# Two tiles of the first count move from ScalarE to VectorE in a top-k attention kernel

## The chip, the cores and the metric

The kernel runs on one core of a Trainium2 chip. The metric is the time of one execution on the device, in microseconds (us); three executions of the kernel before are at hand, and one profiled execution. Engines: PE is TensorE, DVE is VectorE, ACT is ScalarE, POOL is GpSimd, SP is SyncE.

## What is computed

A layer norm, an attention that keeps for each query only the upper half of its scores, a residual, and a gated feed-forward part with a residual. The part that matters here is the selection:

```
x: (16, 1024, 256); 8 heads of 32
scores = q @ k.T / sqrt(32)                      # (16, 8, 1024, 1024)
threshold = top_k(scores, 512)[..., -1:]         # the 512th largest of each row
scores = where(scores < threshold, -1e9, scores)
out = softmax(scores) @ v
x = x + out @ Wo + bo
```

## The kernel before

The program has three parts: the projections, `attend`, and `finish`. `attend` holds the change. It handles 128 groups (16 batches x 8 heads). A group is 1024 queries x 1024 keys; its scores Z are eight tiles (t = 0..7) of 128 queries x 1024 keys in f32, and there are three buffers of Z.

The threshold of each row is found without sorting. A guess for the threshold comes from the first part of the kernel (`shift_in`). ACT counts how many scores of a row lie above it: `sign_out<-Z,tneg` writes Sign(Z - guess) and sums it into a column of `acc`. That is done three times for all eight tiles (first, second and third count: `first`, `second`, `third`, each 8 passes of 128x1024), and after the first and the second count POOL corrects the guess (`tneg`, by small operations on 128x8 tiles; `p1_ready` after the first correction, `p2_ready` after the second). After the third count POOL works out how far off each row still is (`e`, `miss`) and DVE looks whether any row is off too far (`bad_col`, `bad_row`, `bad_int`); if so, a branch on DVE counts exactly. Then POOL writes Y, the distances of the scores to the threshold, into a ring of four buffers (`distances`, operation `Y<-Z,y_scale,y_bias`), and DVE turns their bits (`turn_y`, `Y<-Y`) and takes the eight largest of each row (`rank`, MAX8, `cand<-Y`). From these DVE picks the one at the right place (`near`), POOL makes the threshold of it (`near_z`, `thr`), and DVE marks the scores below it (`drop`, `M<-Z,thr`). PE then computes the scores once more with the mark added (`distance(j)`, 16 half tiles into `ps_d`), ACT takes the exponential (`exponent(j)`, `PR<-ps_d`, 16 per group), and PE multiplies by v (`products`, into `ps_m`).

The work is pipelined over groups: iteration k computes the scores of group k+1 (PE `scores` into `ps_s`, DVE `evacuate`, `Z<-ps_s`) and its first count, the second and third count of group k, the distances and rankings of group k-1, and the drops, exponentials and products of group k-2. Each engine executes its own instruction list in order, written out by hand in the code below; semaphores connect the engines. Nothing else orders them. In one iteration the lists are:

- ACT: 8 passes of the second count with exponentials 0 to 3 among the last of them, 8 of the first count with exponentials 4 to 9, 8 of the third with exponentials 10 to 15, and one copy.
- DVE: drops 0 to 3, the look for bad rows, drops 4 to 7, evacuations 0 and 1, reading of the flag (L1181 ends it), evacuations 2 to 7 (with `turn_y(0)`, `turn_y(1)`, `rank(0)` among the last), then `turn_y` and `rank` alternating up to `rank(7)`, then `near`, and a small transpose.
- POOL: the look after the third count, the start of the next group (`tneg`, `hstep`), then from L832 on the constants of the distances, `distances` 0 to 3, the second correction, `distances` 4 and 5, the parts of the shift for PE (`aug`), `distances` 6 and 7, the first correction (L910 to L919), `near_z` and `thr`.
- PE: `scores` 0 and 1, `distance` 0 to 2, then `scores`, `distance` and `products` in turn.

`distances(n)` needs the ranking four tiles earlier, because the ring has four buffers.

Of the kernel before, what the change touches and what calls it, by code (L numbers as in the profile page):

```python
# [11 lines left out]
P = 128  # L12
# [549 lines left out]
def attend(nc, qs, ks, vs, shifts, att):  # L562

    ctx = ExitStack()
    with ctx:
# [33 lines left out]
        tneg = two(sb, "tneg", [P, T])  # L599
        sign_out = two(sb, "sign_out", [P, N], BF16)  # L600
        acc = [sb(f"acc{r}", [P, T]) for r in range(3)]

        move, square, far = sb("move", [P, T]), sb("square", [P, T]), sb("far", [P, T])
        safe, flip, den = sb("safe", [P, T]), sb("flip", [P, T]), sb("den", [P, T])
# [44 lines left out]
        s_done = sem("s_done")  # L649
        evac_done = sem("evac_done")  # L650
        counted = sem("counted")
        p0_ready = sem("p0_ready")
        p1_ready = sem("p1_ready")
        p2_ready = sem("p2_ready")
# [21 lines left out]
        AUGS = 4  # L676
        BLK = NB * T
        PAIRS = T
        CNT = 3 * T
        UNROLL = 6  # L680
        FIRST = 6

# [26 lines left out]


        def after_second(k):
            return CNT * k + 2 * T

        def after_first(k):
            return T if isinstance(k, int) and k < 0 else CNT * k + 3 * T

        def after_third(k):
            return CNT * k + (3 if isinstance(k, int) and k == GROUPS - 1 else 4) * T

        @block.sync  # L720
        def _(sp):
# [51 lines left out]
        def _(pool):  # L773
# [21 lines left out]
            def iteration(k, par, z, steady=False):  # L795
# [25 lines left out]
                if do_a:  # L821

                    pool.wait_ge(a_loaded[old], turn(k, par, 1, 16 * (LOADS + 1)) + 16 * (LOADS + 1))
                    pool.sem_inc(passed_pool, 1)
                    nc.gpsimd.tensor_scalar(tneg[old][:, :], shift_in[old][:, :], -1.0, None, ALU.mult)
                    nc.gpsimd.tensor_scalar(hstep[old][:, :], shift_in[old][:, :], 0.5 * SPACING, None, ALU.mult)
                    pool.drain().then_inc(p0_ready, 1)

# [77 lines left out]
                if do_a:  # L906

                    pool.wait_ge(counted, after_first(k))
                    pool.sem_inc(passed_pool, 1)
                    nc.gpsimd.tensor_tensor(move[:, :], acc[0][:, :], hstep[old][:, :], ALU.mult)  # L910
                    nc.gpsimd.tensor_tensor(square[:, :], acc[0][:, :], acc[0][:, :], ALU.mult)
                    nc.gpsimd.tensor_scalar(safe[:, :], acc[0][:, :], 0.0, None, ALU.is_equal)
                    pool.drain()
                    nc.gpsimd.tensor_scalar(far[:, :], square[:, :], 4 * GATE, None, ALU.is_gt)
                    nc.gpsimd.tensor_tensor(safe[:, :], safe[:, :], acc[0][:, :], ALU.add)
                    pool.drain()
                    nc.gpsimd.tensor_tensor(move[:, :], move[:, :], far[:, :], ALU.mult)
                    pool.drain()
                    nc.gpsimd.tensor_tensor(tneg[old][:, :], tneg[old][:, :], move[:, :], ALU.subtract)  # L919
                    pool.drain().then_inc(p1_ready, 1)  # L920
# [14 lines left out]
        def _(act):  # L935
            def iteration(k, par, z, steady=False):
# [12 lines left out]
                def first(t):  # L949
                    if t == 0:  # L950
                        act.wait_ge(p0_ready, k + 2)
                    act.wait_ge(evac_done, T * (k + 1) + t + 1)
                    sign(0, t, zn, tneg[old], after_first(k) - T + t)

                def second(t):
                    if t == 0:
# [24 lines left out]
                    if do_d and t >= 4:  # L981
                        exponent(t - 4)
                for t in range(T):
                    if do_a:
                        first(t)
                    if do_d and t >= 1 and t < 7:
                        exponent(t + 3)
# [11 lines left out]
        def _(dve):  # L999
# [4 lines left out]
            def iteration(k, par, z, steady=False):  # L1004
# [177 lines left out]
                if do_a:  # L1182
                    for t in range(2, 6):
                        evacuate(t)

                if do_c:
                    turn_y(0)
                for t in range(2):
                    if do_a:
                        evacuate(6 + t)  # L1190
                    if do_c:
                        turn_y(t + 1)
                        rank(t)
                if do_c:
                    for t in range(2, T):
                        if t + 1 < T:
                            turn_y(t + 1)
                        rank(t)
                if do_c:
                    dve.wait_ge(sel_ready, k)  # L1200
                    dve.wait_ge(ranked, T * k)
# [453 lines left out]
```

## Time and profile before

| | us |
|---|---|
| median of 3 runs | 6603.83 |
| lowest, highest | 6593.18, 6608.06 |
| the profiled execution | 6612.45 |
| its span in the trace | 6610.7 |

The span runs from the first to the last instruction; what lies around it is 1.75 us in this execution. In the rows below, a timeline row reads: start, duration, engine, line, operation, written tile <- read tiles, and in brackets how long the engine was idle before it and what ended that idle time. A ranking's duration overlaps the next instruction's start by some hundredths of a microsecond.

### The profile page before, as it was taken

To read this page: it belongs to the slowest core of one execution; us is meant where nothing else is said; L and a number is where in the kernel's file an instruction comes from. 1 tells how busy PE (TensorE), PEld (TensorE's weight loads), DVE (VectorE), ACT (ScalarE), POOL (GpSimd) and SP (SyncE) were. 2 spreads that over 40 slices of the span, in tenths; PEclk is the share of its full clock that TensorE was granted. 3 is DMA by queue.
4 is the path that set the end of the run, shared out by engine and by line. 5 is a ranking of instruction groups with operands and counts; after the bars stand their busy time and mean duration, and the time that the engine had idled before them with its cause. 6 is when DMAs were issued, how large, how long until landed. Compare 5 with 4: busy or idle time off the path is not lost. (4 is left out here: it accounts for less than half of the span.)

```text
span 6610.7 us, 105948 instructions
## 1 busy us (share of the span) xinstructions
PE 4822.6 (73%) x24252; PEld 2277.9 (34%) x24652; DVE 4955.3 (75%) x8051; ACT 5035.4 (76%) x8882; POOL 3470.3 (52%) x6900
## 2 busy tenths in 40 slices
PE   7766377677776776777777777677777677666887
PEld 4443123233332332332333333233333233224666
DVE  6654588787887887877778887778887878765776
ACT  3333689799998998998989999889999899862333
POOL 2222456566665665665666666566656566542322
PEclk9887788888888888888888888888888888887898
DMA  3443111111111111111111111111111111113332
GB/s 127 135 129 120 53 40 53 38 52 50 47 47 46 47 47 46 47 50 43 47 51 53 48 47 47 46 47 50 54 48 47 46 47 47 46 32 110 110 114 76
DMA packets 425704, 401.65 MB, mean 61 GB/s; under 512 B 217329, under 2 KB 284913, under 8 KB 424689
## 3 DMA queue, kind: packets, MB, share of 16 engines
q1 hardware_dynamic: 424688, 391.55, 20.6%
q14 instruction: 798, 6.53, 0.3%
q8 instruction: 218, 3.57, 0.2%
HBM read 288.36 MB, written 102.24 MB: 59 GB/s over the span
## 5 line engine op out<-in xcount | busy, mean ns | idle before, releaser
L946 ACT ACTIVATE sign_out<-Z,tneg 128x1024 bf16<-128x1024 f32 x3072 | 3510.7, 1145 | 256.6 <-DVE Z L1117 197.1
L1117 DVE TENSOR_SCALAR_CACHE_REDUCE Z<-ps_s,shift_in 128x1024 f32<-128x1024 f32 x1024 | 1298.3, 1280 | 662.3 <-PE ps_s L1235 577.0
L806 POOL TENSOR_SCALAR Y<-Z,y_scale,y_bias 128x1024 f32<-128x1024 f32 x1024 | 1387.3, 1363 | 224.1 <-issue 173.2
L969 ACT ACTIVATE PR<-ps_d 128x512 f32<-128x512 f32 x2048 | 1214.2, 593 | 373.6 <-PE ps_m L1268 204.3
L1268 PE MATMUL ps_m<-PR,v_in 128*64 128x512 f32 x4096 | 1165.4, 649 | 349.5 <-ACT PR L969 349.5
L1252 PE MATMUL ps_d<-qa,ka 128*128 128x512 bf16 x1793 | 744.3, 415 | 714.1 <-DVE M L1107 612.7
L1128 DVE MAX8 cand<-Y 128x8 f32<-128x1024 f32 x1024 | 1234.7, 1215 | 0.0
L1233 PE MATMUL ps_s<-ka,qa 128*128 128x512 bf16 x1919 | 850.0, 443 | 279.6 <-DVE Z L1117 164.6
L1254 PE MATMUL ps_d<-qb,kb 128*128 128x512 bf16 x2048 | 872.5, 426 | 89.2 <-ACT PR L969 59.0
L1123 DVE TENSOR_SCALAR Y<-Y 128x1024 int32<-128x1024 int32 x1024 | 778.0, 760 | 187.0 <-POOL Y L806 187.0
L1257 PEld LDWEIGHTS ps_d<-identb,M 128*128 128x128 bf16 x8192 | 706.9, 107 | 602.4 <-issue 208.5
L1235 PE MATMUL ps_s<-kb,qb 128*128 128x512 bf16 x2048 | 879.7, 430 | 22.2 <-issue 19.6
L1257 PE MATMUL ps_d<-identb,M 128*128 128x128 bf16 x8192 | 883.5, 236 | 0.0
L1107 DVE TENSOR_SCALAR M<-Z,thr 128x1024 bf16<-128x1024 f32 x1024 | 700.6, 747 | 132.6 <-POOLq L930 72.3
L1252 PEld LDWEIGHTS ps_d<-qa,ka 128*128 128x128 bf16 x2048 | 211.4, 103 | 1407.0 <-issue 490.4
L946 ACT ACTIVATION_READ_ACCUMULATOR sign_out<-Z,tneg 128x1 f32 x3072 | 602.8, 196 | 0.0
L1233 PEld LDWEIGHTS ps_s<-ka,qa 128*128 128x128 bf16 x2048 | 225.4, 110 | 843.0 <-DVE Z L1117 378.7
L832 POOL TENSOR_SCALAR below<-e 128x8 f32<-128x8 f32 x128 | 30.3, 237 | 912.8 <-DVEq L1181 912.8
L1268 PEld LDWEIGHTS ps_m<-PR,v_in 128*64 128x64 f32 x4096 | 209.3, 139 | 563.8 <-ACT PR L969 483.4
L1414 POOL TENSOR_TENSOR f_x<-f_x,f_bo 128x256 f32<-128x256 f32 x128 | 157.8, 1268 | 254.4 <-DMA f_x<-in_L_attn_x_dram 254.4
L1235 PEld LDWEIGHTS ps_s<-kb,qb 128*128 128x128 bf16 x2048 | 225.3, 110 | 180.8 <-issue 79.3
L441 PE MATMUL p_pj<-p_xT,p_wk 128*128 128x512 f32 x256 | 151.4, 723 | 136.2 <-DVE p_qrest L297 136.2
(173 smaller groups left out, 5488.3 us busy)
## 6 DMA issues: line engine op xcount, KB each, us to landing
qa<-q_parts SPq DMA_DIRECT2D x512, 128.0 KB
ka<-k_parts SPq DMA_DIRECT2D x256, 128.0 KB
ka<-k_parts SPq DMA_DIRECT2D x512, 64.0 KB
qb<-q_parts SPq DMA_DIRECT2D x256, 128.0 KB
kb<-k_parts SPq DMA_DIRECT2D x512, 64.0 KB
q_parts<-p_qp SPq DMA_DIRECT2D x96, 256.0 KB
k_parts<-p_kp SPq DMA_DIRECT2D x96, 256.0 KB
att<-oT SPq DMA_DIRECT2D x256, 66.0 KB
```

Of the source, the lines that this page charges most:

```text
L806: nc.gpsimd.tensor_scalar(Y[t % YRING][:, :], zo[:, t, :], y_scale[:, t:t + 1], y_bias[:, t:t + 1], ALU.mult, ALU.add).then_inc(y_ready, 1)
L946: nc.scalar.activation(sign_out[t % 2][:, :], source[:, t, :], ACT.Sign, bias=at[:, t:t + 1], scale=BELOW, accum_out=acc[r][:, t:t + 1]).t ...
L969: nc.scalar.activation(PR[j % PRING][:, :], ps_d[j % DB][:, :], ACT.Exp, scale=SCALE).then_inc(exp_done, 1)
L1117: nc.vector.tensor_scalar(zn[:, t, :], ps_s[t % 2][:, :], shift_in[old][:, t:t + 1], None, ALU.add, ALU.max, accum_out=top[:, t:t + 1]).th ...
L1123: nc.vector.tensor_scalar(y, y, TURN_BITS, None, ALU.bitwise_xor).then_inc(turned_y, 1)
L1128: nc.vector.max(cand[:, t, :], Y[t % YRING][:, :]).then_inc(ranked, 1)
L1233: nc.tensor.matmul(ps_s[t % 2][:, s], qa[new][:, t * P:(t + 1) * P], ka[new][:, s], start=True, stop=False)
L1235: last = nc.tensor.matmul(ps_s[t % 2][:, s], qb[new][:, t * P:(t + 1) * P], kb[new][:, s], start=False, stop=True)
L1252: nc.tensor.matmul(ps_d[j % DB][:, :], ka2[par][:, t * P:(t + 1) * P], qa2[par][:, s], start=True, stop=False)
L1254: nc.tensor.matmul(ps_d[j % DB][:, :], kb2[par][:, t * P:(t + 1) * P], qb2[par][:, s], start=False, stop=False)
L1257: last = nc.tensor.matmul(ps_d[j % DB][:, i * P:(i + 1) * P], M[:, nh * (T // NB) + i, t * P:(t + 1) * P], identb[:, :], start=False, stop ...
L1268: last = nc.tensor.matmul(ps_m[h * COLS:(h + 1) * COLS, :], v_in[par][:, t, :], PR[(NB * t + h) % PRING][:, :], start=(t == 0), stop=(t == ...
```

## The change

DVE counts tiles 6 and 7 of the first count, and ACT only tiles 0 to 5 (`FA = 6`). The new operation on DVE compares a tile of Z with the guess, writes the marks in bf16 to a tile `marks` that nothing reads, and sums them into a column of `above`. It stands behind `rank(2)` (tile 6) and behind `rank(3)` (tile 7). POOL copies the guess at the start of a group (`guess`), and ahead of the first correction waits for DVE's counts and turns the two columns of `above` into the form of `acc`. The constants that count ACT's passes follow.

```diff
@@ -599,6 +599,8 @@
         tneg = two(sb, "tneg", [P, T])
         sign_out = two(sb, "sign_out", [P, N], BF16)
         acc = [sb(f"acc{r}", [P, T]) for r in range(3)]
+        above, guess = sb("above", [P, T]), sb("guess", [P, T])
+        marks = sb("marks", [P, N], BF16)
 
         move, square, far = sb("move", [P, T]), sb("square", [P, T]), sb("far", [P, T])
         safe, flip, den = sb("safe", [P, T]), sb("flip", [P, T]), sb("den", [P, T])
@@ -649,6 +651,7 @@
         s_done = sem("s_done")
         evac_done = sem("evac_done")
         counted = sem("counted")
+        counted_dve = sem("counted_dve")
         p0_ready = sem("p0_ready")
         p1_ready = sem("p1_ready")
         p2_ready = sem("p2_ready")
@@ -676,7 +679,9 @@
         AUGS = 4
         BLK = NB * T
         PAIRS = T
-        CNT = 3 * T
+
+        FA = 6
+        CNT = 2 * T + FA
         UNROLL = 6
         FIRST = 6
 
@@ -709,13 +714,13 @@
 
 
         def after_second(k):
-            return CNT * k + 2 * T
+            return CNT * k + FA + T
 
         def after_first(k):
-            return T if isinstance(k, int) and k < 0 else CNT * k + 3 * T
+            return FA if isinstance(k, int) and k < 0 else CNT * k + 2 * FA + T
 
         def after_third(k):
-            return CNT * k + (3 if isinstance(k, int) and k == GROUPS - 1 else 4) * T
+            return CNT * k + (FA if isinstance(k, int) and k == GROUPS - 1 else 2 * FA) + 2 * T
 
         @block.sync
         def _(sp):
@@ -823,6 +828,7 @@
                     pool.wait_ge(a_loaded[old], turn(k, par, 1, 16 * (LOADS + 1)) + 16 * (LOADS + 1))
                     pool.sem_inc(passed_pool, 1)
                     nc.gpsimd.tensor_scalar(tneg[old][:, :], shift_in[old][:, :], -1.0, None, ALU.mult)
+                    nc.gpsimd.tensor_scalar(guess[:, :], shift_in[old][:, :], 1.0, None, ALU.mult)
                     nc.gpsimd.tensor_scalar(hstep[old][:, :], shift_in[old][:, :], 0.5 * SPACING, None, ALU.mult)
                     pool.drain().then_inc(p0_ready, 1)
 
@@ -906,7 +912,11 @@
                 if do_a:
 
                     pool.wait_ge(counted, after_first(k))
+                    pool.wait_ge(counted_dve, (T - FA) * (k + 2))
                     pool.sem_inc(passed_pool, 1)
+
+                    nc.gpsimd.tensor_scalar(acc[0][:, FA:T], above[:, FA:T], 2.0, -float(N), ALU.mult, ALU.add)
+                    pool.drain()
                     nc.gpsimd.tensor_tensor(move[:, :], acc[0][:, :], hstep[old][:, :], ALU.mult)
                     nc.gpsimd.tensor_tensor(square[:, :], acc[0][:, :], acc[0][:, :], ALU.mult)
                     nc.gpsimd.tensor_scalar(safe[:, :], acc[0][:, :], 0.0, None, ALU.is_equal)
@@ -950,7 +960,7 @@
                     if t == 0:
                         act.wait_ge(p0_ready, k + 2)
                     act.wait_ge(evac_done, T * (k + 1) + t + 1)
-                    sign(0, t, zn, tneg[old], after_first(k) - T + t)
+                    sign(0, t, zn, tneg[old], after_first(k) - FA + t)
 
                 def second(t):
                     if t == 0:
@@ -981,7 +991,7 @@
                     if do_d and t >= 4:
                         exponent(t - 4)
                 for t in range(T):
-                    if do_a:
+                    if do_a and t < FA:
                         first(t)
                     if do_d and t >= 1 and t < 7:
                         exponent(t + 3)
@@ -1182,6 +1192,18 @@
                 if do_a:
                     for t in range(2, 6):
                         evacuate(t)
+                def first(t):
+                    if t == FA:
+                        dve.wait_ge(p0_ready, k + 2)
+
+                        if steady or k >= 0:
+                            dve.wait_ge(p1_ready, k + 1)
+                    dve.wait_ge(evac_done, T * (k + 1) + t + 1)
+
+                    wait(dve, counted_dve, (T - FA) * (k + 1) + t - FA)
+                    nc.vector.tensor_scalar(marks[:, :], zn[:, t, :], guess[:, t:t + 1], None, ALU.is_gt,
+                                            ALU.add, accum_out=above[:, t:t + 1]).then_inc(counted_dve, 1)
+
 
                 if do_c:
                     turn_y(0)
@@ -1191,11 +1213,13 @@
                     if do_c:
                         turn_y(t + 1)
                         rank(t)
-                if do_c:
-                    for t in range(2, T):
+                for t in range(2, T):
+                    if do_c:
                         if t + 1 < T:
                             turn_y(t + 1)
                         rank(t)
+                    if do_a and FA <= t + 4 < T:
+                        first(t + 4)
                 if do_c:
                     dve.wait_ge(sel_ready, k)
                     dve.wait_ge(ranked, T * k)
```

On DVE, in the unrolled iterations, from `turn_y(3)` (the first row) to `rank(7)` (the last row holds `rank(6)` and `rank(7)`), before:

```order
L1123 TENSOR_SCALAR Y<-Y 128x1024
L1128 MAX cand<-Y 128x8
L1123 TENSOR_SCALAR Y<-Y 128x1024
L1128 MAX cand<-Y 128x8
L1123 TENSOR_SCALAR Y<-Y 128x1024
L1128 MAX cand<-Y 128x8
L1123 TENSOR_SCALAR Y<-Y 128x1024
L1128 MAX cand<-Y 128x8
L1123 TENSOR_SCALAR Y<-Y 128x1024
L1128 MAX cand<-Y 128x8 x2
```

and now (the new operation is L1204; its names are `marks,above<-Z,guess`; the other lines moved down by 10):

```order
L1133 TENSOR_SCALAR Y<-Y 128x1024
L1138 MAX cand<-Y 128x8
L1204 TENSOR_SCALAR marks,above<-Z,guess 128x1024
L1133 TENSOR_SCALAR Y<-Y 128x1024
L1138 MAX cand<-Y 128x8
L1204 TENSOR_SCALAR marks,above<-Z,guess 128x1024
L1133 TENSOR_SCALAR Y<-Y 128x1024
L1138 MAX cand<-Y 128x8
L1133 TENSOR_SCALAR Y<-Y 128x1024
L1138 MAX cand<-Y 128x8
L1133 TENSOR_SCALAR Y<-Y 128x1024
L1138 MAX cand<-Y 128x8 x2
```

One new operation stands ahead of `turn_y(4)` and one ahead of `turn_y(5)`; all that follows, `turn_y(6)`, `rank(7)` and `near` among it, stands behind both. Nothing ahead of `rank(2)` moved.

On ACT, from the sixth pass of the first count to the first of the third, before:

```order
L946 ACTIVATE sign_out,acc<-Z,tneg 128x1024
L969 ACTIVATE PR<-ps_d 128x512
L946 ACTIVATE sign_out,acc<-Z,tneg 128x1024
L969 ACTIVATE PR<-ps_d 128x512
L946 ACTIVATE sign_out,acc<-Z,tneg 128x1024 x2
L969 ACTIVATE PR<-ps_d 128x512
L946 ACTIVATE sign_out,acc<-Z,tneg 128x1024
```

and now:

```order
L956 ACTIVATE sign_out,acc<-Z,tneg 128x1024
L979 ACTIVATE PR<-ps_d 128x512 x2
L956 ACTIVATE sign_out,acc<-Z,tneg 128x1024
L979 ACTIVATE PR<-ps_d 128x512
L956 ACTIVATE sign_out,acc<-Z,tneg 128x1024
```

The first row is pass 5 of the first count in both, and the double row before is pass 7 of the first and pass 0 of the third count. Passes 6 and 7 are gone, exponentials 8 and 9 stand together, and the third count begins right behind them.

On POOL, around the first correction, now:

```order
L811 TENSOR_SCALAR Y<-Z,y_scale,y_bias 128x1024 x2
L918 TENSOR_SCALAR acc<-above 128x2
L920 TENSOR_TENSOR move<-acc,hstep 128x8
L921 TENSOR_TENSOR square<-acc 128x8
L922 TENSOR_SCALAR safe<-acc 128x8
L924 TENSOR_SCALAR far<-square 128x8
L925 TENSOR_TENSOR safe<-safe,acc 128x8
L927 TENSOR_TENSOR move<-move,far 128x8
L929 TENSOR_TENSOR tneg<-tneg,move 128x8
L937 TENSOR_TENSOR near_z<-near,unscale 128x8
```

The row L918 is new, ahead of the first correction (L920 to L929) and behind `distances` 6 and 7 (L811).

## Rows read from the trace of the kernel before

Groups of the attention part that the prediction names: A is the iteration from 3036.3 to 3074.7 us, the one whose rankings [rows 4] show; C is the iteration from 3113.7 to 3151.9 us. Columns of waits: who waited <- for whom: us in total, times, longest.

**Rows 1.** the page's first lines: busy time (share of the span) and instructions
```profile
span 6610.7 us, 105948 instructions
...
PE 4822.6 (73%) x24252; PEld 2277.9 (34%) x24652; DVE 4955.3 (75%) x8051; ACT 5035.4 (76%) x8882; POOL 3470.3 (52%) x6900
```

**Rows 2.** the line that starts every group's POOL chain, over the run
```profile
L832 POOL TENSOR_SCALAR below<-e x128: 235/237/238, 751.0 to 5891.1; 128x8 f32<-128x8 f32 x128
```

**Rows 3.** waits from 1400 to 5400 us: in total, times, longest
```profile
DVE Z L1117 <- PE ps_s L1235: 402.4, 429, 3.4
...
DVE Y L1123 <- POOL Y L806: 126.7, 101, 2.2
...
POOL e L813 <- ACT sign_out L946: 63.4, 63, 3.7
...
DVE bad_col L1016 <- POOLq L819: 41.0, 100, 0.9
```

**Rows 4.** the timeline of DVE, rankings 2 to 7 of one group, and its last step
```profile
3063.09 1.21 DVE L1128 MAX8 cand<-Y 128x8 f32<-128x1024 f32 x1
3064.22 0.71 DVE L1123 TENSOR_SCALAR Y<-Y 128x1024 int32<-128x1024 int32 x1
...
3068.32 0.75 DVE L1123 TENSOR_SCALAR Y<-Y 128x1024 int32<-128x1024 int32 x1 [0.52 <-POOL Y L806]
...
3073.95 0.22 DVE L1210 TENSOR_REDUCE near<-picked_y 128x8 f32<-128x64 f32 x1
```

**Rows 5.** the timeline of POOL in the same group
```profile
3046.33 0.24 POOL L832 TENSOR_SCALAR below<-e 128x8 f32<-128x8 f32 x1 [5.98 <-DVEq L1181]
...
3061.43 2.80 POOL L806 TENSOR_SCALAR Y<-Z,y_scale,y_bias 128x1024 f32<-128x1024 f32 x2 [0.37 <-issue]
...
3067.09 2.88 POOL L806 TENSOR_SCALAR Y<-Z,y_scale,y_bias 128x1024 f32<-128x1024 f32 x2 [0.37 <-issue]
...
3074.37 0.20 POOL L927 TENSOR_TENSOR near_z<-near,unscale 128x8 f32<-128x8 f32 x1 [2.18 <-DVE near L1210]
```

**Rows 6.** the timeline of ACT, its first sign pass of the third count
```profile
3062.64 1.14 ACT L946 ACTIVATE sign_out<-Z,tneg 128x1024 bf16<-128x1024 f32 x1
```

**Rows 7.** the timeline of DVE, an exact count by the same operation
```profile
2999.30 1.28 DVE L1024 TENSOR_SCALAR_CACHE_REDUCE Y<-Z,p 128x1024 f32<-128x1024 f32 x1
3000.51 0.08 DVE L1024 DVE_READ_ACCUMULATOR Y<-Z,p 128x1 f32 x1
```

**Rows 8.** windows: the first 11.6 us of group A and of group C
```profile
core 0: us, PE busy (x) PEld busy (x) DVE busy (x) ACT busy (x) POOL busy (x), PEclk, DMA share, GB/s
3036.30:3047.90 11.60, 6.17 (x23) 2.96 (x25) 8.80 (x16) 10.00 (x19) 4.07 (x12) 0.57 0.32 81
...
3113.70:3125.30 11.60, 7.81 (x37) 3.65 (x37) 9.54 (x16) 11.29 (x22) 3.85 (x13) 0.74 0.36 96
```

**Rows 9.** the timeline of PE, the first distance tile of A and of C
```profile
3039.62 0.61 PE L1252 MATMUL ps_d<-qa,ka 128*128 128x512 bf16 x1 [3.94 <-DVE M L1107]
...
3117.03 0.39 PE L1252 MATMUL ps_d<-qa,ka 128*128 128x512 bf16 x1 [1.05 <-DVE M L1107]
```

**Rows 10.** the timeline of DVE, last step before A, before C and of C
```profile
3035.49 0.22 DVE L1210 TENSOR_REDUCE near<-picked_y 128x8 f32<-128x64 f32 x1
...
3112.90 0.22 DVE L1210 TENSOR_REDUCE near<-picked_y 128x8 f32<-128x64 f32 x1
...
3151.12 0.22 DVE L1210 TENSOR_REDUCE near<-picked_y 128x8 f32<-128x64 f32 x1
```

**Rows 11.** DVE's waits in group A and in group C
```profile
DVE Z L1117 <- PE ps_s L1235: 4.8, 5, 2.1
...
DVE Y L1123 <- POOL Y L806: 0.5, 1, 0.5
...
DVE Z L1117 <- PE ps_s L1235: 3.7, 5, 1.4
DVE Y L1123 <- POOL Y L806: 1.9, 1, 1.9
```

## Prediction, written before the changed kernel ran

> **What bounds the kernel now.** I read the first lines of the page first. No engine is full: ACT is busy for 76% of the span, DVE for 75%, PE for 73%, POOL for 52% [rows 1]. These are averages over three parts. In the attention part one group starts its POOL chain every (5891.1 - 751.0) / 127 = 40.5 us, exact counts included [rows 2], and ACT has 24 passes to make in that time. Three engines that busy call for the waits, so I read next who waits for whom in the even stretch from 1400 to 5400 us, about 99 groups [rows 3]. Two waits matter. DVE waits for POOL's Y 101 times, 126.7 us, or 1.27 us per group. And DVE waits 402.4 us for PE's scores, 4.1 us per group. ACT is last only at one place: POOL's `e`, behind the third count, waits for ACT 0.64 us per group, and the look for bad rows waits for POOL 0.41 us.
>
> The timelines say which of these stand on a closed path. In group A POOL starts at 3046.33, is never held by another engine until its distances 6 at 3067.09 [rows 5], and DVE, which has nothing left to do, waits 0.52 us for them and turns the bits at 3068.32 [rows 4]. From there DVE runs to `near` at 3073.95, POOL's `near_z` has waited for that 2.18 us [rows 5], the threshold releases the drops, and drops, two evacuations and the flag release POOL's next chain. That is the cycle: POOL in its middle, DVE at both ends. DVE's own work, with its waits for PE, is a second cycle that is shorter by just the wait for Y: 0.5 us in A, 1.9 us in C [rows 11], 1.27 us in the mean. ACT is on neither, except through the look for bad rows.
>
> **What the change removes.** Two passes of ACT at 1.14 us [rows 6], 2.3 us per group. What can it be worth? Behind these passes ACT goes straight into the third count, and that needs POOL's second correction, which is done just before POOL starts distances 4 at 3061.43 [rows 5]. ACT started the third count at 3062.64 in A [rows 6], so only about 1.2 us of the 2.3 come through there; the rest becomes a new wait of ACT for POOL. What does come through shortens the wait of `e` (0.64 us) and by it the wait of the look for bad rows, 0.41 us in the mean [rows 3]. It does not go to nothing, since its smallest value in the groups around A is 0.18 us, POOL's own small operations. I take 0.2 us per group of gain, bounds 0 and 0.41. In front of ACT's exponentials 0 and 1 stand the drops, so an earlier ACT only waits there.
>
> **What it adds on DVE.** Two operations per group, compare and sum over 128x1024. The trace has the same operation in the exact counts, f32 written in place of bf16: 1.28 us long, its accumulator read 1.21 us after its start [rows 7], and after such operations the next one starts with the accumulator read. I take 1.2 us each, 2.4 us per group. They stand between `rank(2)`, over at 3064.22 in A, and `turn_y(6)`, which waited until 3068.32. So they eat the wait for Y first. What is left is 2.4 - 1.27 = 1.1 us per group; and since 2.4 is more than the longest of these waits, 2.2 [rows 3], no group has slack left over, and the mean may be subtracted. From then on DVE, not POOL, closes the cycle.
>
> A rule of the Trainium skill speaks against this price: VectorE: DVE Perf Modes, section on the perf-mode tiers, lets a scalar operation on f32 in SBUF run at two elements per cycle, as `turn_y` and the drops do. By it each count would take about as long as `turn_y`, 0.7 us, 1.4 us for two, and nearly nothing would be left after the wait for Y. The trace shows 1.28 us for the form with a sum, and the sum goes by that.
>
> **What it adds on POOL.** The copy of the guess is one more 0.24 us operation (the size of `below`, [rows 2]) in front of L832, where POOL has waited 5.98 us for DVE [rows 5]. The rescaling of two columns and its pipeline flush, about 0.4 us, come behind distances 7 and in front of `near_z`, which waited 2.18 us. Both are hidden; without that cover they would cost 0.6 us per group. DVE's counts are over more than 1 us before distances 7, so POOL's new wait on them holds nothing. The first correction comes 0.4 us later, and ACT needs it only at the next second count. `distances(7)` needs `rank(3)`, now 1.2 us later, about 3067.2 against a start near 3068.4: still free.
>
> **What is late next: PE's clock.** PE has nothing to do between the last products of one group and the first drops of the next. In A it was idle 3.94 us before the first distance, in C 1.05 us [rows 9]. In A's first 11.6 us the granted clock was 0.57, in C's 0.74 [rows 8], and DVE then waited 4.8 us for scores in A, 3.7 us in C [rows 11]. The change stretches just this idle time from both sides: the last exponentials come 1 to 2 us earlier, and the drops later by what DVE is late (2.4 - 0.5 = 1.9 us in A, 0.5 us in C). So every group should come to look like A or a little worse. Against the mean wait for scores, 4.1 us, A's 4.8 is 0.7 us more. I take 0.45 us, as part of the groups are like A already; bounds 0 and 1.0.
>
> **Sum.** 1.1 - 0.2 + 0.45 = 1.35 us per group. With 127 group intervals that is 171 us. Against the profiled execution, 6612.45, it makes 6784; the profiled execution lies 8.6 us above the median of the runs shown (6603.83), so I say 6775, or 2.6% slower. A check by whole groups: A lasts from 3035.49 to 3073.95 [rows 4, 10], 38.46 us; less its 0.52 us wait and plus 2.4 that is 40.3. C lasts from 3112.90 to 3151.12 [rows 10], 38.22 us; less 1.9 and plus 2.4 that is 38.7. If all groups take A's form, the step from the mean of A and C, 38.3, is 2.0 us, 254 us in all (6858); if they keep their forms it is the mean of 1.9 and 0.5, less 0.2, so 1.0 us or 127 us (6731); with C's form for all 0.4 us, 51 us (6655).
>
> **Rivals.**
> 1. *DVE's price is half*: with bf16 marks the count runs as fast as `turn_y`, 0.7 us [rows 4]. Then 1.4 stands against 1.27 us of wait, less 0.2 on ACT's side, which is no change, 6604. Against it stands the 1.28 of [rows 7]. Chance 0.06. This is what the rule of the Trainium skill's page VectorE: DVE Perf Modes, named above, would do here.
> 2. *Faster: ACT is the real limit.* If the look for bad rows sets the pace (it waited 0.9 us at the longest [rows 3]), an earlier third count gives back up to 0.9 - 0.2 = 0.7 us per group, and in groups of C's form, whose wait for Y is 1.9 us, DVE pays only 0.5. That would be 0.2 us per group gained, 25 us: 6580. It decides only if nearly all groups wait 1.9 us or more for Y. The mean of 1.27 speaks against it. Chance 0.05.
> 3. *PE's clock costs more*: idle for 6 us or so, PE stays at the lower of its levels through the first products too, and DVE waits another microsecond for scores: 6850 to 6900. Chance 0.08.
> 4. *The groups keep their forms or better*, below 6680: 0.05, about 6650.
>
> **How the numbers follow.** The forecast has 0.76, with a range of its own from 6680 (1.1 - 0.41 + 0, 0.7 us per group or 89 us, 6693, and a little room) to 6850 (1.1 - 0.2 + 1.0, 1.9 us or 241 us, 6845, and the 6858 of the whole groups pulls up a little). The range given is the same, since the rest holds little more than 2 in 10. Three runs of the kernel before lie within 0.23%, so 0.2% is about what can be told from no change. Slower: 0.76 + 0.08 + 0.05 = 0.89; faster 0.05 from rival 2; same 0.06 from rival 1.
>
> **What would show it.** The wait of DVE for Y at `turn_y(6)` is gone or nearly so; POOL's `near_z` waits longer than 2.18 us, by about the 1.1 to 1.9 us that DVE is late; the new operation lasts near 1.28 us; ACT's busy time falls by about 2 x 1.14 x 128 = 290 us and its waits for POOL's second correction and for distances 0 and 1 appear; PE's idle time before the first distance is near 6 us in all groups, and the waits for scores lie near 4.8 us per group. I am wrong if the wait for Y stays (POOL still closes the cycle), if the new operation is near 0.7 us, or if the period of a group does not grow.

## The result, and the profile after

The changed kernel takes 6790.17 us (median of 4 runs, 6785.0 to 6821.59) against 6599.62 (4 runs, 6593.18 to 6608.06) on the same chip: a ratio of 1.0298, 95% interval 1.0263 to 1.0332. The change costs about 190 us. The forecast was 6775 us, in a range from 6680 to 6850.

The first lines of the page of the changed kernel (line numbers moved by up to 24):

```profile
span 6784.0 us, 106739 instructions
...
PE 4928.1 (73%) x24652; PEld 2300.1 (34%) x24652; DVE 5296.2 (78%) x8563; ACT 4790.0 (71%) x8370; POOL 3553.5 (52%) x7156
```

ACT is busy 245 us less than before (about 290 was forecast), DVE 341 us more [rows 1]. The start of POOL's chain, over the run:

```profile
L838 POOL TENSOR_SCALAR below<-e x128: 235/235/238, 741.0 to 6062.1; 128x8 f32<-128x8 f32 x128
```

(6062.1 - 741.0) / 127 = 41.90 us from group to group, against 40.47 before [rows 2]: 1.43 us more, 181 us in all. The span grew by 173 us, since the parts in front of the first and behind the last group came out 8 us shorter in this execution.

The waits from 1400 to 5400 us, about 95.5 groups (before, it was 99), in the columns of [rows 3]:

```profile
PE ps_d L1276 <- DVE M L1117: 690.8, 192, 7.3
...
DVE Z L1127 <- PE ps_s L1259: 447.0, 461, 2.1
ACT PR L979 <- PE ps_d L1281: 409.5, 311, 3.2
POOL near_z L937 <- DVE near L1234: 376.2, 96, 4.6
...
ACT sign_out L956 <- POOLq L884: 41.8, 49, 1.3
...
DVE bad_col L1026 <- POOLq L824: 18.5, 96, 0.9
```

Four things are to be seen. DVE waiting for Y, 126.7 us before, has no row at all in this stretch (22.2 of the 23.3 us that it has over the whole run lie behind it). POOL's `near_z` waits 376.2 / 96 = 3.9 us for DVE, where the one of [rows 5] waited 2.18. The look for bad rows waits 18.5 / 96 = 0.19 us, where it was 41.0 / 100 = 0.41. And DVE waits 447.0 / 95.5 = 4.7 us per group for PE's scores, 4.1 before. ACT, which lost two passes, waits for PE's distances (4.3 us per group) and for POOL's second correction (0.44 us).

One group on DVE, its new operations and what is behind them:

```profile
2276.30 1.22 DVE L1138 MAX8 cand<-Y 128x8 f32<-128x1024 f32 x1
2277.43 1.26 DVE L1204 TENSOR_SCALAR_CACHE_REDUCE marks<-Z,guess 128x1024 bf16<-128x1024 f32 x1
2278.62 0.08 DVE L1204 DVE_READ_ACCUMULATOR marks<-Z,guess 128x1 f32 x1
2278.62 0.69 DVE L1133 TENSOR_SCALAR Y<-Y 128x1024 int32<-128x1024 int32 x1
...
2280.36 1.26 DVE L1204 TENSOR_SCALAR_CACHE_REDUCE marks<-Z,guess 128x1024 bf16<-128x1024 f32 x1
2281.55 0.08 DVE L1204 DVE_READ_ACCUMULATOR marks<-Z,guess 128x1 f32 x1
2281.55 1.45 DVE L1133 TENSOR_SCALAR Y<-Y 128x1024 int32<-128x1024 int32 x1
...
2284.05 0.67 DVE L1133 TENSOR_SCALAR Y<-Y 128x1024 int32<-128x1024 int32 x1
...
2289.55 0.22 DVE L1234 TENSOR_REDUCE near<-picked_y 128x8 f32<-128x64 f32 x1
```

and on POOL in the same group:

```profile
2280.07 2.38 POOL L811 TENSOR_SCALAR Y<-Z,y_scale,y_bias 128x1024 f32<-128x1024 f32 x2 [0.37 <-issue]
2282.53 0.51 POOL L918 TENSOR_SCALAR acc<-above 128x2 f32<-128x2 f32 x1
...
2289.97 0.20 POOL L937 TENSOR_TENSOR near_z<-near,unscale 128x8 f32<-128x8 f32 x1 [4.51 <-DVE near L1234]
```

A count starts at 2277.43 and the next operation at 2278.62: 1.19 us. The two counts are in the list before `turn_y(6)`, which now starts at 2284.05 and waits for nothing; POOL had its Y of distances 6 and 7 under way since 2280.07. In group A it was the other way round [rows 4, 5]. POOL's rescaling at 2282.53 lies in a stretch where it would wait anyway.

DVE's new operation and its bit turns on the page of the changed kernel (last: idle time before them):

```profile
L1133 DVE TENSOR_SCALAR Y<-Y 128x1024 int32<-128x1024 int32 x1024 | 825.8, 806 | 23.3 <-POOL Y L811 23.3
...
L1204 DVE TENSOR_SCALAR_CACHE_REDUCE marks<-Z,guess 128x1024 bf16<-128x1024 f32 x256 | 322.1, 1258 | 0.3
```

and the bit turns on the page of the kernel before:

```profile
L1123 DVE TENSOR_SCALAR Y<-Y 128x1024 int32<-128x1024 int32 x1024 | 778.0, 760 | 187.0 <-POOL Y L806 187.0
```

The count costs what the exact count did (1258 ns against the 1.28 us of [rows 7]). The bit turns got 46 ns longer each, 0.37 us per group. The mean hides where it happened. One bit turn, `turn_y(5)` behind the second count, took 0.67 us in the mean before and 1.27 us after, while `turn_y(0)` got 0.2 us shorter. In the group above `turn_y(5)` took 1.45 us, and it starts at 2281.55 while POOL makes distances 6 and 7 (2280.07 to 2282.45). Over the whole run of the changed kernel, the 284 bit turns that start inside one of POOL's distances took 1128 ns in the mean, and of the other 740 none took more than 764 ns.

A table by stretches closes the account. It is worked out from the timelines, as the mean over the groups (85 to 92) that have no exact counts and no end of the unrolled loop in them:

| stretch of a group, us | before | change | DVE only (1) | doubled (3) | gaps (4) | change, PE busy (5) | before, PE busy (6) |
|---|---|---|---|---|---|---|---|
| thr to POOL's `below` | 10.22 | 9.93 | 10.01 | 9.88 | 10.05 | 9.97 | 10.02 |
| to distances 4 | 14.92 | 14.66 | 14.74 | 14.77 | 14.81 | 14.92 | 14.82 |
| to distances 6 | 6.05 | 5.69 | 5.55 | 5.46 | 6.07 | 4.87 | 5.40 |
| to `turn_y(6)` | 1.28 | 3.71 | 3.77 | 5.03 | 1.38 | 2.52 | 1.45 |
| to `near` | 5.62 | 5.56 | 5.55 | 5.50 | 5.63 | 5.58 | 5.61 |
| to the next thr | 0.77 | 0.77 | 0.77 | 0.77 | 0.77 | 0.77 | 0.77 |
| DVE: `below` to evacuation 7 | 12.45 | 12.78 | 12.76 | 12.10 | 12.51 | 10.72 | 11.08 |
| DVE: from there to `turn_y(6)` | 9.80 | 11.29 | 11.29 | 13.16 | 9.75 | 11.59 | 10.59 |

Before, `turn_y(6)` started 1.28 us behind the start of distances 6, which is about how long one of POOL's distances lasts: POOL released it. After, it starts 3.71 us behind. The three stretches ahead of it became shorter, 0.9 us together, and still the group is 1.46 us longer, by the 2.43 us in that one row. That row is DVE's.

### The profile page after: what moved, and what is told of

It is laid out like the page before. It is cut to its first block and busy times, and to the rows that moved or that the text cites. A ratio compares the mean times of both kernels' runs of the same rounds, so it can differ in the third digit from the quotient of the medians.

```text
span 6784.0 us, 106739 instructions
## 1 busy us (share of the span) xinstructions
PE 4928.1 (73%) x24652; PEld 2300.1 (34%) x24652; DVE 5296.2 (78%) x8563; ACT 4790.0 (71%) x8370; POOL 3553.5 (52%) x7156
## 5 line engine op out<-in xcount | busy, mean ns | idle before, releaser
L956 ACT ACTIVATE sign_out<-Z,tneg 128x1024 bf16<-128x1024 f32 x2816 | 3214.2, 1143 | 324.6 <-DVE Z L1127 190.4
L1276 PE MATMUL ps_d<-qa,ka 128*128 128x512 bf16 x2048 | 899.8, 439 | 943.9 <-DVE M L1117 925.8
L811 POOL TENSOR_SCALAR Y<-Z,y_scale,y_bias 128x1024 f32<-128x1024 f32 x1024 | 1318.3, 1294 | 222.8 <-issue 186.3
L1292 PE MATMUL ps_m<-PR,v_in 128*64 128x512 f32 x4096 | 1134.6, 633 | 307.3 <-ACT PR L979 307.3
L1257 PE MATMUL ps_s<-ka,qa 128*128 128x512 bf16 x2048 | 911.6, 445 | 276.9 <-DVE Z L1127 161.6
L1281 PEld LDWEIGHTS ps_d<-identb,M 128*128 128x128 bf16 x8192 | 724.9, 110 | 636.1 <-issue 267.1
L1278 PE MATMUL ps_d<-qb,kb 128*128 128x512 bf16 x2048 | 896.9, 438 | 0.0
L1133 DVE TENSOR_SCALAR Y<-Y 128x1024 int32<-128x1024 int32 x1024 | 825.8, 806 | 23.3 <-POOL Y L811 23.3
L956 ACT ACTIVATION_READ_ACCUMULATOR sign_out<-Z,tneg 128x1 f32 x2816 | 546.6, 194 | 0.0
L1204 DVE TENSOR_SCALAR_CACHE_REDUCE marks<-Z,guess 128x1024 bf16<-128x1024 f32 x256 | 322.1, 1258 | 0.3
```

The costliest lines, as they stand in the source:

```text
L811: nc.gpsimd.tensor_scalar(Y[t % YRING][:, :], zo[:, t, :], y_scale[:, t:t + 1], y_bias[:, t:t + 1], ALU.mult, ALU.add).then_inc(y_ready, 1)
L956: nc.scalar.activation(sign_out[t % 2][:, :], source[:, t, :], ACT.Sign, bias=at[:, t:t + 1], scale=BELOW, accum_out=acc[r][:, t:t + 1]).t ...
L1133: nc.vector.tensor_scalar(y, y, TURN_BITS, None, ALU.bitwise_xor).then_inc(turned_y, 1)
L1257: nc.tensor.matmul(ps_s[t % 2][:, s], qa[new][:, t * P:(t + 1) * P], ka[new][:, s], start=True, stop=False)
L1276: nc.tensor.matmul(ps_d[j % DB][:, :], ka2[par][:, t * P:(t + 1) * P], qa2[par][:, s], start=True, stop=False)
L1278: nc.tensor.matmul(ps_d[j % DB][:, :], kb2[par][:, t * P:(t + 1) * P], qb2[par][:, s], start=False, stop=False)
```

## The experiments

Each run is compared with runs of the kernel before on the same chip, whose median was 6593 to 6606 us on the different chips. Of the edits, the lines that matter are shown, with dots for what is left out; the comments are added here.

**1. DVE's counts without ACT's relief.** The change, but ACT keeps eight passes of the first count.

```diff
-        FA = 6
+        FA = T
+        FD = 6      # DVE's first tile; CNT and ACT's loop go by FA
...
```

> DVE makes its two counts as in the change, but ACT keeps all eight passes of the first count (DVE's sums overwrite equal sums). Theory (DVE closes the cycle, its counts first eat the wait for Y): 1.1 us per group and a part of PE's idle time, about 1.2 us x 127 on top of 6600, so 6750, between 6720 and 6775; the difference to the change, 15 to 70 us, is what ACT's earliness costs by PE's longer idle time. Rival (ACT's earliness does nothing at all): 6785 to 6795. Rival (ACT's two passes did help, by up to 2.3 us per group): above 6830.

Measured: 6802.04 us, ratio 1.031 (1.0292 to 1.0327). The theory missed by 50 us, and nothing is left for the share of ACT's earliness: the time is that of the change, 12 us above it. The first rival, that ACT's earliness does nothing at all, is nearest, 7 us below what was measured. The waits show why the theory missed:

```profile
PE ps_d L1277 <- DVE M L1118: 499.8, 190, 5.4
...
DVE Z L1128 <- PE ps_s L1260: 439.0, 462, 2.1
POOL near_z L938 <- DVE near L1235: 379.5, 96, 4.6
...
DVE bad_col L1027 <- POOLq L825: 19.2, 95, 0.9
```

PE's wait for the drops fell from 690.8 to 499.8 us, as it should when ACT is not early. DVE's wait for scores did not follow: 439.0 us against 447.0. So the cost of the change is in DVE's list, as forecast, but the length of PE's idle time was the wrong handle for the waits for scores. The last row tells something else: the look for bad rows waits 19.2 / 95 = 0.20 us here too, where ACT was relieved of nothing. A group that DVE makes 1.5 us longer gives ACT more time for its third count anyway.

**2. One tile.**

```diff
-        FA = 6
+        FA = 7      # and a third sign_out buffer for ACT's odd number of passes
...
```

> Only tile 7 of the first count goes to DVE (FA = 7), ACT counts seven. Theory (the waits for Y of 0.5 to 2.15 us take up one count of 1.2 us nearly whole): mean excess 0.25 us, less 0.2 for the look for bad rows, plus 0.2 for PE's clock: about 0.25 us per group, 6630, between 6600 and 6665. Rival (each count costs the same, half of the 190 us): 6695. Rival (ACT's pass was worth something): below 6595.

Measured: 6653.14 us, ratio 1.0075 (1.0053 to 1.0097). In range. The first count costs 55 us, the second about 135: not the same, as a linear price would have it. The wait for Y took up most of the first: in these 4000 us, 28.0 us are left of the 126.7.

**3. Each count made twice.**

```diff
...
+                    nc.vector.tensor_scalar(marks2[:, :], zn[:, t, :], guess[:, t:t + 1], None, ALU.is_gt,
+                                            ALU.add, accum_out=above2[:, t:t + 1])
                     nc.vector.tensor_scalar(marks[:, :], zn[:, t, :], guess[:, t:t + 1], None, ALU.is_gt,
```

> Each of DVE's two counts is made twice, the second copy into tiles that nothing reads. Theory (after the change DVE's list is the closed path and nothing is left of the wait for Y): two more counts cost their full 1.2 us each, 2.4 x 127 = 305 us on 6790, so 7095, between 7065 and 7115. Rival (slack is left on DVE, or another engine closes the cycle): below 7040.

Measured: 6978.93 us, ratio 1.0587 (1.0568 to 1.0606): 189 us on top of the change, where the theory said 305. The miss is not slack in front of `turn_y(6)`, since there was no wait for Y here either:

```profile
POOL near_z L938 <- DVE near L1237: 424.9, 94, 4.6
...
DVE Z L1128 <- PE ps_s L1262: 363.5, 440, 2.1
...
DVE bad_col L1027 <- POOLq L825: 24.1, 94, 0.9
```

DVE's wait for scores fell to 363.5 / 94 = 3.9 us per group, 0.8 less than in the change, and its bit turns took 0.5 us less per group (5.94 against 6.43, sums over the timelines of the groups without exact counts). 2.4 - 0.8 - 0.5 = 1.1 us per group; measured from the timelines, 41.42 - 40.35 = 1.07 in the groups without exact counts. (189 us would be 1.5 per group. The profiled execution, 6951.36 us, was the fastest of the four, and the groups with exact counts got 2 us longer.) The bit turns were shorter again because `turn_y(5)` now starts behind POOL's distances 6 and 7: 0.69 us in the mean. PE's idle time ahead of distance 0 was the same as in the change, 5.4 us.

**4. The same counts in another place.** DVE counts tiles 0 and 1: tile 0 right behind the reading of the flag, tile 1 behind evacuation 3. ACT counts tiles 2 to 7, with exponentials 4 to 9 one behind each of these passes.

```diff
...
                 if do_a:
+                    first(0)
-                    for t in range(2, 6):
+                    for t in range(2, 4):
                         evacuate(t)
+                    first(1)
+                    for t in range(4, 6):
+                        evacuate(t)
```

> DVE counts tiles 0 and 1 in place of 6 and 7: tile 0 right behind the reading of the flag, tile 1 behind evacuation 3, where DVE waits for PE's scores; ACT counts tiles 2 to 7. The amounts of work on DVE, ACT and POOL are those of the change. Theory (only the place on DVE's list costs): the 2.4 us vanish in the waits for scores (4.1 us per group before), the wait for Y at turn 6 comes back, and the time is near 6600, between 6560 and 6650, with PE's clock as the uncertain part. Rival (DVE's or POOL's added work costs wherever it stands, or the evacuations come late and PE waits for them): 6700 to 6800.

Measured: 6591.26 us (10 runs), ratio 0.9985 (0.9974 to 0.9996). The whole 190 us is gone, with the same work on each engine. The waits:

```profile
DVE Y L1133 <- POOL Y L811: 123.8, 100, 2.1
...
DVE marks L1201 <- issue: 104.9, 66, 5.6
DVE Z L1127 <- PE ps_s L1261: 99.3, 200, 1.4
...
DVE marks L1201 <- DVE Z L1127: 30.3, 34, 1.0
```

DVE waits 99.3 us for scores in place of 402.4 [rows 3], another 135.2 us in front of the counts themselves, and the wait for Y is back at 123.8 (126.7 before). The work went into one wait, and the other stayed.

**5. The change with PE kept busy.** Blank products fill most of PE's idle time while it waits for the drops: 12 of them ahead of distance 0, 6 ahead of distance 1.

```diff
...
+                    if j < 2 and (steady or k > 2):
+                        if j == 0:
+                            pe.wait_ge(exp_done, BLK * g)
+                        for i in range((12, 6)[j]):
+                            nc.tensor.matmul(ps_d[j][:, :], identb[:, :], blank[:, :], start=True, stop=True)
                     if j == 0:
                         pe.wait_ge(d_loaded[par], turn(k, par, -2, 16 * (LOADS + 1)) + 16 * (LOADS + 1))
```

> The change, and PE multiplies a blank 128x512 tile 12 times ahead of distance 0 and 6 times ahead of distance 1 of each group, into banks that these overwrite, where it otherwise stands idle waiting for the drops. Theory (DVE closes the cycle, and with it DVE's waits for scores, 4.7 us per group, which follow PE's granted clock): PE comes out of the idle time at its full clock more often, the waits for scores fall by 0.7 to 1.5 us per group, and the time by about as much: 6600 to 6700. Rival (PE's clock has no part in it, or POOL closes the cycle): 6780 to 6800. Rival (the blank products run at the low level and hold distance 0 back): above 6800.

Measured: 6604.41 us (10 runs), ratio 0.9996 (0.9984 to 1.0009). In range. As much as the change had cost, 186 us, comes back by another road:

```profile
POOL near_z L939 <- DVE near L1236: 256.2, 99, 4.5
...
DVE Z L1129 <- PE ps_s L1261: 226.0, 353, 1.7
...
DVE Z L1129 <- issue: 68.7, 42, 5.5
...
DVE Y L1135 <- POOL Y L813: 5.2, 10, 0.5
```

DVE waits 226.0 / 99 = 2.3 us per group for scores, against 4.7. With the waits in front of evacuations that the profile puts down to nothing (68.7 us here, 26.4 in the change) it is 3.0 against 5.0. Its wait for Y is still nearly nothing: DVE closes the cycle here too, over a shorter way. The granted clock, over the same stretch in the change:

```profile
1400.00:5400.00 4000.00, 2944.78 (x15273) 1216.96 (x15270) 3340.06 (x5146) 3249.13 (x5835) 2385.84 (x5162) 0.82 0.17 46
```

and with the blank products:

```profile
1400.00:5400.00 4000.00, 3191.94 (x17342) 1334.53 (x17689) 3498.67 (x5334) 3347.36 (x6061) 2480.82 (x5361) 0.94 0.19 48
```

**6. The kernel before with PE kept busy** (5 and 5 blank products).

> The kernel before with 5 blank products ahead of distance 0 and 5 ahead of distance 1. Theory (POOL's chain closes the cycle before the change, and shorter waits for scores only lengthen DVE's wait for Y): the waits for scores fall, the wait for Y at turn 6 grows by nearly as much, and the time moves by no more than 20 to 40 us, 6560 to 6600. Rival (PE's clock sets the pace before as well): falls like the change with blank products, by 90 us or more, below 6510.

Measured: 6516.35 us, ratio 0.9863 (0.9836 to 0.9891), 90 us faster than the runs beside it (6605.87). It lies between the two statements, at the edge of the rival's: the theory's 20 to 40 us were too few.

```profile
DVE Z L1119 <- PE ps_s L1237: 247.2, 364, 2.8
...
DVE Y L1125 <- POOL Y L808: 223.2, 172, 2.1
...
POOL Y L808 <- DVE cand L1130: 2.9, 4, 1.9
```

Its mechanism is there: the wait for scores fell from 402.4 to 247.2 us and the wait for Y rose from 126.7 to 223.2, so DVE's gain is given back for the most part. What was left out is that POOL's distances 4 and 5 wait for DVE's first rankings now and then. In the kernel before that was this row:

```profile
POOL Y L806 <- DVE cand L1128: 40.4, 57, 1.9
```

0.4 us per group, 0.03 with blank products. In the table, the stretch from distances 4 to 6 is 0.65 us shorter. About half of that is this wait; the rest lies in POOL's small operations between distances 5 and 6, 2.28 us before and 1.93 us here, for a cause that no run isolates. The stretch from thr to `below`, with the look for bad rows in it, gave another 0.2 us.

**7. Both: counts in the waits for scores, PE kept busy** (8 and 6).

> DVE's counts in the waits for scores, as in the earlier run, and 8 blank products ahead of distance 0 and 6 ahead of distance 1. Theory (POOL closes the cycle here too): 6530 to 6590, a little below the kernel before, by the look for bad rows that no longer waits for ACT. Rival (with shorter waits for scores the two counts no longer fit, and DVE closes the cycle): 6600 to 6700.

Measured: 6552.45 us (6 runs, 6521.73 to 6565.06), ratio 0.9902 (0.9878 to 0.9926). In range, and faster than the kernel before. Its median lies 36 us above that of run 6, though the two intervals touch. DVE's waits for scores are down to 7.4 us in 4000, but it waits 239.6 us for Y, so the counts still fit and POOL closes the cycle, as the theory had it. What is longer than in run 6 is the stretch from `below` to distances 4, 15.1 us against 14.8; why was not tested.

**8 to 10. ACT's relief alone.** Without DVE's counts two tiles lose their first correction, and more rows would call for exact counts. So these three have the bound for bad rows at 1e12 (`WINDOW`): no exact counts, and rows that are off too far stay so. The first is the kernel before, the second the change, the third the change without DVE's two counts:

```diff
-WINDOW = (REACH + 0.5) ** 2 + 0.5
+WINDOW = 1e12
...
-                    if do_a and FA <= t + 4 < T:
-                        first(t + 4)
```

> The kernel before with the bound for bad rows at 1e12, so that DVE's exact counts are never made (rows that are off too far stay as they are). A control for the next two: the groups that made exact counts took 58.4 us in place of 38.9, 19.5 us each, some 8 to 11 of them: 6600 - 160 to 215, so 6385 to 6445.

Measured: 6447.99 us, 3 us above the range.

> The changed kernel with the same bound. The change costs 1.5 us in each group without exact counts, so the difference to the control stays near 190 us: 6575 to 6635.

Measured: 6656.43 us (6626.68 to 6658.21), 208 us above the control; 21 us above the range.

> The changed kernel with the same bound and without DVE's two counts: ACT makes six passes of the first count, nobody counts tiles 6 and 7, and their guess is not corrected there. Compared with the control. Theory (ACT is on the path only through the look for bad rows, 0.2 us per group): 0 to 45 us below the control. Rival (ACT's two passes are worth their time, 2.3 us per group): 200 to 290 us below the control. Rival (an ACT that is early costs by PE's idle time): above the control by 20 us or more.

Measured: 6411.39 us (6408.49 to 6412.51), 37 us below the control, 0.3 us per group. Two passes less on ACT, 2.3 us per group, are worth an eighth of their time. The control's waits:

```profile
POOL e L813 <- ACT sign_out L946: 73.2, 66, 4.6
...
DVE bad_col L1016 <- POOLq L819: 40.4, 102, 0.9
```

and without the passes:

```profile
DVE bad_col L1026 <- POOLq L825: 24.8, 102, 1.1
...
POOL e L819 <- ACT sign_out L956: 15.6, 23, 4.5
```

The relief came through where the prediction put it, 40.4 to 24.8 us at the look for bad rows, behind 73.2 to 15.6 us of POOL waiting for ACT.

**11. More blank products in the kernel before** (8 and 8).

> The kernel before with 8 blank products ahead of distance 0 and 8 ahead of distance 1 in place of 5 and 5. With 5 and 5 DVE's waits for scores were 3.0 us per group (4.3 before) and the time 6516. Theory (what is left is POOL's chain; more blank products find little to give): 6500 to 6530. Rival (they outlast the idle time, 2.2 and 2.4 us, and hold distances 0 and 1 back): above 6530. Rival (the clock still gives): below 6490.

Measured: 6504.40 us, ratio 0.9865 (0.9847 to 0.9884). In range. This is the fastest of the kernels that make the exact counts, 4.2% under the change and 1.4% under the kernel before.

**12. The change with blank products ahead of distance 0 only** (12 and none).

> The change with 12 blank products ahead of distance 0 and none ahead of distance 1. Theory (the long idle time ahead of distance 0, 5.4 us, is what lowers the clock for the waits for scores): most of the 186 us comes back, 6610 to 6660. Rival (the second, shorter wait for drops ahead of distance 1, 2 us, lowers it again by itself): 6700 to 6790.

Measured: 6748.43 us, ratio 1.0233 (1.0214 to 1.0252). In the rival's range: only 42 of the 186 us come back. That the short idle time ahead of distance 1 is enough by itself is not shown by it, since 12 blank products do not fill the long one here. In one group:

```profile
3101.95 0.38 PE L1283 MATMUL ps_d<-qa,ka 128*128 128x512 bf16 x1 [2.65 <-DVE M L1119]
...
3105.28 0.61 PE L1283 MATMUL ps_d<-qa,ka 128*128 128x512 bf16 x1 [2.51 <-DVE M L1119]
```

The first row is distance 0, at PE's upper level (0.38 us), the second distance 1, at the lower (0.61 us), each behind some 2.5 us of waiting. Of 87 groups without exact counts, distance 0 began at the lower level in 47 and distance 1 in 79; in the change it was 83 and 87, in run 5 it was 1 and 7. So the blank products ahead of distance 0 kept the clock up to there in half of the groups, and it was down behind the second wait in nearly all. The waits for scores follow that:

```profile
DVE Z L1129 <- PE ps_s L1261: 412.0, 443, 2.1
```

412.0 us against 447.0 in the change and 226.0 with blank products at both places, at this granted clock:

```profile
1400.00:5400.00 4000.00, 3125.80 (x16233) 1320.39 (x16535) 3363.53 (x5169) 3263.37 (x5868) 2410.69 (x5193) 0.88 0.18 47
```

## Why the prediction was right, and where it was not

- *The cycle: POOL in the middle, DVE's list shorter by the wait for Y.* Right. The counts ate that wait first, and after it the time went up: one tile 55 us, two tiles 190 us (run 2 and the change). Moved to another place of the same list, they cost nothing (run 4).
- *2.4 us per group for the counts.* 2 x 1.19 in the timeline. Right. The rule of the Trainium skill, VectorE: DVE Perf Modes, section on the perf-mode tiers, by which they would have taken half, does not hold for the form with a sum here: 1258 ns with bf16 written.
- *1.1 us left after the wait for Y.* From evacuation 7 to `turn_y(6)` the stretch grew by 11.29 - 9.80 = 1.49 us. In these groups the counts less the wait are 2.37 - 1.35 = 1.0 us. The rest is the bit turns ahead of `turn_y(6)`, 2.61 us before and 3.18 after, less 0.1 us of shorter rankings. The sum had no term for them: the counts pushed `turn_y(5)` into the time of POOL's distances 6 and 7, where it takes 1.27 us in place of 0.67. With doubled counts it starts behind them and is short again.
- *0.2 us gained at the look for bad rows.* The size is right, 0.41 to 0.19, but the price was put on the wrong thing. ACT's relief does bring such a gain where DVE is not late: 0.3 us per group in run 10. In run 1, though, ACT was relieved of nothing and the wait fell to 0.20 all the same; the stretch from thr to `below` went from 10.22 to 10.01 us there and to 9.93 in the change. DVE being late brings the gain too, and on top of that the relief was worth about 0.1 us, 12 us in the medians. What did not come through became waits of ACT, for POOL's second correction and for PE, as said.
- *0.45 us by PE's clock.* The waits put down to PE grew by 0.6 us per group, but those in front of the evacuations that are put down to nothing fell from 56.5 to 26.4 us, 0.3 per group; together it is 0.3 us over all groups, 0.44 in those without exact counts. The size was near; the step to it failed. The prediction had it that a longer idle time of PE means a lower clock and longer waits. Run 1 has a shorter idle time (3.3 us against 5.4) and the same waits; run 3 has the same idle time and waits that are 0.8 us shorter. Over 87 of the groups of the table the waits for scores in the change go with the mean granted clock of the 12 us that begin 2 us behind thr (correlation -0.88) and not with the idle time ahead of distance 0 (0.08); in the kernel before, where groups A and C come from, they went with both (-0.82 and 0.63). Two groups of the change in a row show it. Their first 11.6 us:

```profile
2249.50:2261.10 11.60, 6.36 (x24) 2.96 (x25) 8.77 (x16) 7.44 (x15) 4.93 (x14) 0.50 0.19 48
2290.30:2301.90 11.60, 6.33 (x32) 3.31 (x33) 9.53 (x16) 7.47 (x16) 4.99 (x14) 0.59 0.20 47
```

their idle times ahead of distance 0:

```profile
2252.74 0.61 PE L1276 MATMUL ps_d<-qa,ka 128*128 128x512 bf16 x1 [6.55 <-DVE M L1117]
...
2293.57 0.60 PE L1276 MATMUL ps_d<-qa,ka 128*128 128x512 bf16 x1 [6.50 <-DVE M L1117]
```

and DVE's waits for scores in the first:

```profile
DVE Z L1127 <- PE ps_s L1259: 5.4, 5, 2.1
```

and in the second:

```profile
DVE Z L1127 <- PE ps_s L1259: 3.8, 5, 1.3
```

  6.5 us idle both times, and 5.4 against 3.8 us of waits. What counts is how long PE stays at the lower of its two levels (0.50 is 1.2 GHz for the whole stretch) once it works again, and that differed between groups with the same idle time for a reason that no run here isolates. Run 5 shows that the clock is worth 1.7 us per group (40.32 less 38.63, the sums of the table) when it is kept up through both idle times, and run 12 that blank products ahead of distance 0 alone bring back 42 us, 0.3 per group.
- *POOL is never held between `below` and distances 6.* True of group A, not of the mean: 0.4 us per group of waiting for DVE's first rankings. It did no harm to this forecast, and it is why run 6 was underestimated.
- *POOL's added work is hidden.* Right: `near_z` waits 3.9 us, and the stretches up to distances 6 got shorter, not longer.

Per group the forecast was 1.35 us and the measurement 1.43, or 1.46 in the groups of the table: 0.3 less up to `below`, 0.3 more from there to evacuation 7, 1.5 more up to `turn_y(6)`. The bit turns were missing from the forecast, and the counts less the wait, the clock and the operations that became shorter each came out 0.1 or so under it. Against the profiled execution the sum said 6784 us and 6785.7 came out; the median of the runs lies 15 us above the forecast. That missing and surplus terms nearly balance is luck, and so is the 0.2 us at the look for bad rows, which would have come without ACT's relief.

## What to carry to other kernels

Before adding work to an engine, look for which of its waits the work would stand in: 2.4 us of counts vanished in DVE's waits for scores (4.1 us per group) and cost 190 us in front of its wait for Y (1.3 us), whatever the busiest engine was relieved of. An engine that is busy 76% of the time but on the closed path at one place only gave back an eighth of what it was relieved of. Where two engines close cycles of nearly the same length, price an edit by their difference. And look what the operations behind the added ones now meet: the two counts pushed one bit turn beside POOL's distances, which cost 0.6 us per group.

## What the runs showed of the hardware

Work that computes nothing made the kernel faster. Blank products in PE's idle time took the mean granted clock of the kernel before from 0.861 to 0.917 (medians of the runs) and its time from 6593 to 6504 us (run 11); in the change from 0.829 to 0.914 and from 6790 to 6604. With blank products ahead of distance 0 only, the clock was 0.867 and most of the loss stayed (run 12). The bit turns on DVE took 760, 806 and 756 ns in the mean in the kernel before, in the change and with doubled counts, at the same work, and POOL's distances went from 1363 ns to 1294 in the change. The bit turns that start inside one of POOL's distances took 903 ns in the mean before, 1128 in the change and 1068 with doubled counts, the others 691, 683 and 682; which operations of the two engines meet is different in each.
